# Feed forward with binary weights: up products of one sequence beside down products of the one before, norms two ahead

### Which function is being tuned?

```python
def _binarize(w):
    alpha = mean(abs(w), axis=1, keepdims=True)
    return alpha * sign(w)

h = layernorm(x) * (1 + scale) + shift          # x: 8 x 512 x 128
y = gelu(h @ _binarize(w1).T + b1)              # w1: 512 x 128
y = y @ _binarize(w2).T + b2                    # w2: 128 x 512
x = x + gate * y
```

### Which lines change?

- The class Binary now holds the raw weights, and latent_attention issues their loads.
- The block of binarise is gone; its steps stand at the head of feed_forward's block, with the transposes going through the banks of the up products.
- On TensorE the up products of sequence s+1 alternate, quarter by quarter, with the down products of sequence s; the transposes of sequence s+2 stand ahead of them.
- On ScalarE the modulation of s+2 stands ahead of the gelus of s+1. On VectorE the norm of s+3 stands ahead of the finish of s-1 and the low part of s+2. On GpSimd the reciprocal root of s+3 stands ahead of the gate products of s.
- The loops over sequences are unrolled. The router's inputs are a scope of their own, closed ahead of the experts' raw weights.

```diff
@@ -1193,13 +1193,18 @@
 
     def __init__(self, m):
 
-        self.h_hi, self.h_lo = m.sb("moe_h_hi", [P, B, N], F32R), m.sb("moe_h_lo", [P, B, N], F32R)
-        self.logits, self.weights = m.sb("moe_logits", [P, TILES, E_ALL]), m.sb("moe_weights", [P, TILES, E_ALL])
-        self.gate_hi, self.gate_lo, self.up_hi, self.up_lo = (
-            m.sb("moe_" + n, [P, UNITS, P], F32R) for n in ("gate_hi", "gate_lo", "up_hi", "up_lo"))
+        self.weights = m.sb("moe_weights", [P, TILES, E_ALL])
         self.down = m.sb("moe_down", [P, UNITS, P])
         self.y_shared = m.sb("moe_y_shared", [P, B, T, D])
         self.products = m.sb("moe_product", [P, B, DYN_UNITS, N])
+
+    def inputs(self, m):
+
+
+        self.h_hi, self.h_lo = m.sb("moe_h_hi", [P, B, N], F32R), m.sb("moe_h_lo", [P, B, N], F32R)
+        self.logits = m.sb("moe_logits", [P, TILES, E_ALL])
+        self.gate_hi, self.gate_lo, self.up_hi, self.up_lo = (
+            m.sb("moe_" + n, [P, UNITS, P], F32R) for n in ("gate_hi", "gate_lo", "up_hi", "up_lo"))
 
     def product(self, s, u):
         return self.products[:, s, u, :]
@@ -1507,7 +1512,7 @@
-def latent_attention(nc, a, k, w):
+def latent_attention(nc, a, k, w, binary):
@@ -1550,6 +1555,10 @@
...
+            @block.sync
+            def _(eng):
+                binary.load(eng, a)
@@ -1901,98 +1910,48 @@
-        self.sign1T = m.sb("b_sign1T", [P, Q1, P], F32R)
-        self.sign2T = m.sb("b_sign2T", [P, Q1, D])
-        self.alpha1, self.b1 = m.sb("b_alpha1", [P, Q1]), m.sb("b_b1", [P, Q1])
-        self.alpha2, self.b2 = m.sb("b_alpha2", [P, D]), m.sb("b_b2", [P, D])
-
-
-def binarise(nc, a, k, w):
...
-                eng.dma_start(w1[:, :, :], a["L1_ffn_w1"].rearrange("(q p) d -> p q d", p=P)).then_inc(in_done, 16)
-                eng.dma_start(w2[:, :], a["L1_ffn_w2"]).then_inc(in_done, 16)
-                eng.dma_start(b1_rows[:, :], a["L1_ffn_b1"].rearrange("(q p) -> q p", p=P)).then_inc(in_done, 16)
-                eng.dma_start(w.b2[:, :], a["L1_ffn_b2"].partition_broadcast(P)).then_inc(in_done, 16)
...
+        self.w1, self.w2, self.b1_rows = m.sb("z_w1", [P, Q1, D]), m.sb("z_w2", [P, HID]), m.sb("z_b1_rows", [Q1, P])
+        self.b2 = m.sb("b_b2", [P, D])
+        self.in_done = m.sem("z_in")
+
+    def load(self, eng, a):
+        eng.dma_start(self.w1[:, :, :], a["L1_ffn_w1"].rearrange("(q p) d -> p q d", p=P)).then_inc(self.in_done, 16)
+        eng.dma_start(self.w2[:, :], a["L1_ffn_w2"]).then_inc(self.in_done, 16)
+        eng.dma_start(self.b1_rows[:, :], a["L1_ffn_b1"].rearrange("(q p) -> q p", p=P)).then_inc(self.in_done, 16)
+        eng.dma_start(self.b2[:, :], a["L1_ffn_b2"].partition_broadcast(P)).then_inc(self.in_done, 16)
+
+
+def feed_forward(nc, a, k, w, out):
+
+
     with ExitStack() as stack:
         m = Memory(nc, stack)
-        w1, w2, b1_rows = m.sb("z_w1", [P, Q1, D]), m.sb("z_w2", [P, HID]), m.sb("z_b1_rows", [Q1, P])
+        norm = Norm(m, k, 1, SB, CB)
+        sign1T, sign2T = m.sb("b_sign1T", [P, Q1, P], F32R), m.sb("b_sign2T", [P, Q1, D])
+        alpha1, b1, alpha2 = m.sb("b_alpha1", [P, Q1]), m.sb("b_b1", [P, Q1]), m.sb("b_alpha2", [P, D])
         sign1, sign2 = m.sb("z_sign1", [P, Q1, D]), m.sb("z_sign2", [P, HID])
...
-        ps_1, ps_2, ps_b, ps_a = (m.ps("z_ps_" + n) for n in ("1", "2", "b", "a"))
...
+        ps_b = m.ps("z_ps_b")
...
@@ -2001,71 +1960,133 @@
             def _(eng):
                 norm.pool_setup(eng)
                 norm.pool_rstd(eng, 0, 0)
-
-                def body(s, nxt, p):
-                    if nxt is not None:
-                        norm.pool_rstd(eng, nxt, 1 - p)
-                    eng.wait_ge(scaled_done, s)
-                    eng.tensor_tensor(gate_alpha[:, p, :], w.alpha2[:, :], k.gates[:, s, 3, :], ALU.mult)
+                eng.memset(ones[:, :], 1.0).then_inc(ones_done, 1)
+                norm.pool_rstd(eng, 1, 1)
+                norm.pool_rstd(eng, 2, 0)
+                eng.wait_ge(alpha2_done, 1)
+                for s in range(B):
+                    p = s % 2
+                    if s + 3 < B:
+                        norm.pool_rstd(eng, s + 3, 1 - p)
+                    if s >= 2:
+                        eng.wait_ge(scaled_done, s - 1)
+                    eng.tensor_tensor(gate_alpha[:, p, :], alpha2[:, :], k.gates[:, s, 3, :], ALU.mult)
                     eng.tensor_tensor(gate_b2[:, p, :], w.b2[:, :], k.gates[:, s, 3, :], ALU.mult).then_inc(gates_done, 1)
                     eng.wait_ge(gates_done, s + 1)
                     eng.wait_ge(norm.xn_done, s + 1)
                     eng.tensor_tensor(k.x[:, s, :, :], k.x[:, s, :, :],
                                       gate_b2[:, p, :].unsqueeze(1).to_broadcast([P, T, D]), ALU.add).then_inc(pre_done, 1)
 
-                one_ahead(eng, body)
-
             @block.tensor
             def _(eng):
-                norm.tensor_turn(eng, ps_h, 0, 0)
-
-                def body(s, nxt, p):
+                def turn(s):
+                    eng.wait_ge(h_done, s)
+                    norm.tensor_turn(eng, ps_h, s, s % 2)
+
+                def up(s, q):
+                    if q == 0:
+                        eng.wait_ge(hi_done, s + 1)
+                        eng.wait_ge(lo_done, s + 1)
+                    if s > 0:
+                        eng.wait_ge(gelu_done, (s - 1) * Q1 + q + 1)
+                    eng.matmul(ps_up[q][:, :], sign1T[:, q, :], h_hi[:, s % 2, :], start=True, stop=False)
+                    eng.matmul(ps_up[q][:, :], sign1T[:, q, :], h_lo[:, s % 2, :], start=False, stop=True).then_inc(up_done, 1)
+
+                def down(s, q):
+                    eng.wait_ge(gelu_done, s * Q1 + q + 1)
+                    if q == 0 and s >= 2:
+                        eng.wait_ge(scaled_done, s - 1)
+                    for t in range(T):
+                        last = eng.matmul(ps_y[s % 2][:, t * P:(t + 1) * P], hidden[:, s % 2, q, t * P:(t + 1) * P], sign2T[:, q, :],
+                                          start=(q == 0 and t == 0), stop=(q == Q1 - 1), skip_group_check=True)
+                    if q == Q1 - 1:
+                        last.then_inc(y_done, 1)
+
+                eng.wait_ge(signs_done, 1)
+                for q in range(Q1):
+                    last = eng.transpose(ps_up[0][:, q * P:(q + 1) * P], sign1[:, q, :], k.ident[:, :])
+                last.then_inc(sign_turned, 1)
+                eng.wait_ge(signs_done, 2)
+                for q in range(Q1):
+                    last = eng.transpose(ps_up[1][:, q * P:(q + 1) * P], sign2[:, q * P:(q + 1) * P], k.ident[:, :])
+                last.then_inc(sign_turned, 1)
+                eng.transpose(ps_b[:, 0:Q1], w.b1_rows[:, :], k.ident[0:Q1, 0:Q1]).then_inc(sign_turned, 1)
+                turn(0)
+                eng.wait_ge(signs_kept, 3)
+                eng.wait_ge(diag_done, 1)
+                eng.wait_ge(ones_done, 1)
+                eng.matmul(ps_b[:, P:P + D], ones[:, :], diag[:, :], start=True, stop=True).then_inc(spread, 1)
+                for q in range(Q1):
+                    up(0, q)
+                turn(1)
+                for s in range(B):
+                    if s + 2 < B:
+                        turn(s + 2)
+                    for q in range(Q1):
+                        down(s, q)
+                        if s + 1 < B:
+                            up(s + 1, q)
+
+            @block.scalar
+            def _(eng):
+                eng.wait_ge(w.in_done, 64)
+                eng.activation(flat(sign1), flat(w.w1), ACT.Sign).then_inc(signs_done, 1)
+                eng.activation(sign2[:, :], w.w2[:, :], ACT.Sign).then_inc(signs_done, 1)
+                eng.activation(flat(size1), flat(w.w1), ACT.Abs).then_inc(sizes_done, 1)
+                eng.activation(size2[:, :], w.w2[:, :], ACT.Abs).then_inc(sizes_done, 1)
+                eng.wait_ge(sign_turned, 1)
+                eng.activation(flat(sign1T), ps_up[0][:, :], ACT.Copy).then_inc(signs_kept, 1)
+                eng.wait_ge(sign_turned, 2)
+                eng.activation(flat(sign2T), ps_up[1][:, :], ACT.Copy).then_inc(signs_kept, 1)
+                eng.wait_ge(sign_turned, 3)
+                eng.activation(b1[:, :], ps_b[:, 0:Q1], ACT.Copy).then_inc(signs_kept, 1)
+
+                def modulate(s):
+                    if s >= 2:
+                        eng.wait_ge(lo_done, s - 1)
+                    norm.scalar_modulate(eng, ps_h, hT[:, s % 2, :], s).then_inc(h_done, 1)
+                    eng.wait_ge(h_done, s + 1)
+                    if s >= 2:
+                        eng.wait_ge(up_done, (s - 1) * Q1)
+                    eng.activation(h_hi[:, s % 2, :], hT[:, s % 2, :], ACT.Copy).then_inc(hi_done, 1)
+
+                def gelu(s, q):
+                    eng.wait_ge(up_done, s * Q1 + q + 1)
+                    if s >= 2:
+                        eng.wait_ge(y_done, s - 1)
+                    if q == 0 and s == 0:
```

(161 more changed lines are left out.)

### What does the profiler show before the change?

How to read it: one execution, slowest core, us unless ns; L and a number is a source line. 1 busy time by engine, 2 the same in 40 slices (tenths; PEclk the granted TensorE clock), 3 DMA queues, 4 the chain that set the end, 5 groups by cost and what they waited for, 6 DMA issues and landing times. The chain is left out here.

```text
span 960.6 us, 15327 instructions
## 1 busy us (share of the span) xinstructions
PE 806.2 (84%) x4850; PEld 537.7 (56%) x4850; DVE 616.5 (64%) x1399; ACT 461.8 (48%) x838; POOL 472.3 (49%) x469
## 2 busy tenths in 40 slices
PE   2788888989669988795889999999999999882776
PEld 2355555656458866694446455555565656332665
DVE  4266566776458586483566787787878777433564
ACT  0434444444134377330237575756666666531553
POOL 7333223332124387453008494949485858680343
PEclk9989899999869999896669999999999999996899
DMA  6311111111010000200000000000000000000011
GB/s 228 100 32 34 35 44 44 44 46 44 2 50 2 4 1 1 61 1 1 1 1 1 2 1 2 1 2 0 1 0 1 1 2 1 2 0 26 11 34 44
DMA packets 24660, 21.69 MB, mean 23 GB/s; under 512 B 6338, under 2 KB 19377, under 8 KB 24346
## 3 DMA queue, kind: packets, MB, share of 16 engines
q1 hardware_dynamic: 24218, 20.83, 8.0%
q0 software_dynamic: 384, 0.13, 0.1%
HBM read 10.31 MB, written 2.11 MB: 13 GB/s over the span
## 5 line engine op out<-in xcount | busy, mean ns | idle before, releaser
L1862 DVE TENSOR_REDUCE a_top<-a_ps_m 128x1 f32<-128x512 f32 x256 | 166.9, 666 | 60.5 <-PE a_ps_m L1641 59.9
L1780 ACT ACTIVATE a_expo<-a_ps_s 128x512 f32<-128x512 f32 x256 | 149.5, 603 | 77.0 <-PE a_ps_s L1651 72.7
L1592 POOL TENSOR_TENSOR a_expo_sum<-a_expo_sum,a_expo 128x512 f32<-128x512 f32 x112 | 146.7, 1310 | 17.1 <-ACT a_expo L1780 6.1
L646 DVE TENSOR_TENSOR masked<-ps_e,causal 128x512 f32<-128x512 f32 x128 | 86.1, 684 | 52.1 <-PE ps_e L400 51.8
L1641 PE MATMUL a_ps_m<-a_key_hi,a_q_hi 128*128 128x512 f32 x256 | 109.2, 431 | 11.8 <-DVE a_top L1862 8.8
L1650 PE MATMUL a_ps_s<-a_q_both,a_key_hi 128*128 128x512 f32 x256 | 112.5, 439 | 1.9 <-ACT a_expo L1780 0.6
L1592 POOL TENSOR_TENSOR a_expo_sum<-a_expo 128x512 f32<-128x512 f32 x56 | 72.0, 1286 | 71.7 <-ACT a_expo L1780 71.7
L1651 PE MATMUL a_ps_s<-a_q_hi,a_key_lo 128*128 128x512 f32 x256 | 102.7, 401 | 0.0
L1831 DVE RECIPROCAL a_inverse<-a_total 128x64 f32<-128x64 f32 x128 | 66.5, 532 | 24.5 <-ACT a_total L1769 24.5
L400 PE MATMUL ps_e<-q_heads,k_stack 128*128 128x512 f32 x128 | 62.3, 547 | 23.5 <-DMA q_heads<-q_stack 19.9
L1650 PEld LDWEIGHTS a_ps_s<-a_q_both,a_key_hi 128*128 128x128 f32 x256 | 49.1, 192 | 56.0 <-ACT a_expo L1780 40.0
(11 more groups left out here) (350 smaller groups left out, 1763.2 us busy)
## 6 DMA issues: line engine op xcount, KB each, us to landing
q_heads<-q_stack SPq DMA_DIRECT2D x128, 64.0 KB, 2.0
x<-in_L_attn_x_dram SPq DMA_DIRECT2D x8, 256.0 KB, 2.8
gates<-gate_scratch SPq DMA_DIRECT2D x1, 2048.0 KB, 6.9
out_dram<-x SPq DMA_DIRECT2D x8, 256.0 KB, 2.3
spread_raw<-in_spread_dram SPq DMA_DIRECT2D x1, 1024.0 KB, 6.9
wmod<-in_L_wmod_dram SPq DMA_DIRECT2D x2, 384.0 KB, 3.4
f_wo<-in_L_attn_W_O_dram SPq DMA_DIRECT2D x1, 512.0 KB
z_w<-in_L_ffn_w_dram SPq DMA_DIRECT2D x2, 256.0 KB
```

The costliest lines, as they stand in the source:

```text
L646: eng.tensor_tensor(masked[:, n % MASKED, :].rearrange("p (j n) -> p j n", j=J0), ps_e[n % 2][:, :].rearrange("p (j n) -> p j n", j=J0), c ...
L1592: eng.tensor_tensor(expo_sum[:, h % RING, :], expo[:, h % RING, 0, :] if t == 1 else expo_sum[:, h % RING, :], expo[:, h % RING, t, :], AL ...
L1780: eng.activation(expo[:, h % RING, t, :], ps_s[n % 2][:, :], ACT.Exp, scale=SCALE).then_inc(expo_done, 1)
L1862: eng.tensor_reduce(top[:, n:n + 1], ps_m[n % 2][:, :], AX.X, ALU.max).then_inc(top_done, 1)
```

### What were the times without the change?

| | before |
|---|---|
| median of 3 runs | 966.1 us (962.11 to 966.5) |
| the profiled execution's own time | 962.49 us |
| its span | 960.6 us |
| busy share of PE, DVE, ACT, POOL | 84%, 64%, 48%, 49% |
| mean granted TensorE clock | 0.917 of full speed |
| instructions | 15327 |

### What was expected?

A latency chain between engines, not an engine, was taken to bound the kernel where the change acts. From 966.1 us, 6.6 less for the front and 9 less for the steps gave about 950.5 us, range 943 to 957.

### Did it help?

The edit saved 1.2% of the run time.

| | before | after |
|---|---|---|
| median | 964.11 us (4 runs, 960.98 to 966.5) | 951.4 us (4 runs, 950.7 to 954.23) |
| ratio | | 0.9884, 95% interval 0.9851 to 0.9916 |
| the profiled execution's own time | 962.49 us | 951.17 us |
| its span | 960.6 us | 949.3 us |
| busy share of PE, DVE, ACT, POOL | 84%, 64%, 48%, 49% | 85%, 65%, 49%, 50% |

The account below looks back on a forecast made before the run.

Parts of the forecast that it names:

- The front: Start of the feed forward: up products begin near 885 instead of 891.8 us, 6 to 7 us less, all on the path.
- The reasons: At the front: load hidden, one block boundary gone, first norm beside the signs; reciprocal root near 879 us, normalised rows near 880.
- The steps: From one sequence to the next: products no longer wait for their own sequence's norm; seven steps 4 to 13 us less, likely 9.
- The forecast of 7.6 us a step while norms remain: Steps with norms still to do: VectorE's work and GpSimd's gate products beside the normalisation give 7.6 us; 6.3 at best.
- 2.5 was forecast: Normalisation beside GpSimd's gate products, as in the old second sequence: 2.51 us instead of about 1.1.
- the forecast 6.2 us of TensorE's own work: Floor of a step once products stop waiting for their own sequence's norm: PE's busy 6.2 us a sequence.
- likely 9: Expected saving in us over the seven steps, within a range of 4 to 13.
- the bounds: Savings of 4 and 13 us over the seven steps, with 6.3 us a step at best and 7.6 while norms remain.
- the tail behind the last down product stays: End of the kernel: the time behind the last down product was taken as unchanged.
- A step of 9.6 us: Rival in the steps: VectorE's 8.2 us chain plus 1.4 collision; seven steps add 10, ending near 969 us; slower: 0.02.

### Why was the prediction right, and the term that it left out?

**The cause.** The kernel went from 964.11 to 951.4 us for two reasons, both in the last stage, from the end of the latent attention to the end of the span, which took 86.6 us before and 73.5 after. The front alone (weights loaded early and binarised inside the feed forward's block) shortened the stage by 7.1 us. The new order of the sequences alone, with its unrolled loops, shortened it by 5.2, in an execution whose weight load took 0.9 us longer than before. The sum, 12.2, is nearly the 13.0 of the whole change.

**The front, forecast 6 to 7 us.** It was 6.75: the first up product came 17.7 us behind the latent attention before and 11.0 after. The reasons also held. The reciprocal root was expected near 879 us and normalised rows near 880; they ended at 880.6 and 881.7 in an execution whose stage began 1.7 us later. With the early load as the only change, 4.8 of those microseconds were gained, so the wait for the load was the larger share, and merging the two blocks, so that the first norm runs beside the binarising, the smaller. The second norm ahead of the first low part cost some of it back: with the front alone and the old order the first up product came 9.5 us behind the latent attention.

**The steps, forecast 9 us less over seven steps.** They took 9.5 less (47.9 us from the first sequence's first up product to the last's, 57.4 before). The forecast of 7.6 us a step while norms remain, as VectorE's own round and the collision of GpSimd's gate products with the normalisation, matches the 7.3, 7.7 and 7.6 us of the fourth to sixth steps, and the normalisation took 2.4 us where 2.5 was forecast. With these products left out from the third sequence on, it took 1.11 us and those steps 6.0 to 6.4, around the forecast 6.2 us of TensorE's own work. The sum hit for another reason than its parts. Norms remain beside six of the seven steps, and six at 7.6 and one at 6.3 would have been only 5.5 less than the measured 57.4; the "likely 9" was a value between the bounds and not worked out. The first three steps were quicker than 7.6, 6.5 to 6.7, although in the second and third the normalisation was as long (2.4 us), because VectorE has no finish to do in its first rounds and so runs ahead: such a round took 6.0 us, and one with a finish 7.3. The last step took 5.4, with no transposes left on TensorE. That these made up the 9 is luck.

**The step that failed: "the tail behind the last down product stays", taken as all there is at the end.** That tail nearly stayed (5.7 and 6.3 us). But a pipeline that is filled must be emptied. From the last sequence's first up product to its finish it now takes 8.4 us, before 5.7, as three quarters of the previous sequence's down products lie between its up products. This 2.7 us belongs to the sum and was missing in it. With it the sequences gained 6.9 and not 9.5, and the stage 13.0 where the forecast had 15.6. That the median still came out at 951.4 beside 950.5 is in part luck, as the median of the kernel before was 966.1 us when the forecast was made and 964.11 beside the result; measured from there, 15.6 less would have been 948.5.

**The rivals.** A step of 9.6 us, from the old chain with a collision added, did not come, as the old step already held a collision of its own: the low part took 1.8 us beside GpSimd and 0.7 with the products left out, and the step fell from 8.2 to 7.1. The change moved that collision from the low part to the normalisation rather than adding one. Unrolled loops in the old order took 1.2 us off the stage and no measurable time off the whole, so they are not the main cause. The new order with its loops kept was not run.

### What carries over to other kernels?

When a step is pipelined deeper, add up three things apart: what the front gains, the new step times the number of steps, and what it costs to fill and to empty the pipeline; here emptying took back 2.7 of 9.5 us. The first steps can be shorter than the steady one, as work that comes late in the round (here the finish) is not there yet. Look at what each operation of a secondary engine will run beside after a reorder: the same GpSimd work cost 1.1 us a step in one place and 1.3 in another, and leaving it out of most sequences gained nearly as much in the old order (4.9 us of the stage) as the new order did by itself (5.2). A wait that is taken off a front uncovers the next one: the early load gained 4.8 of the 5.3 us that the signs had waited, and with the blocks merged GpSimd's semaphore clears came into the path.

### What did the runs show of the hardware?

- Giving back semaphores has a price once nothing hides it: GpSimd cleared one every 0.07 us for 2.7 us, and its first operation came 3.1 us behind the latent attention in the kernels before and after alike.
- A VectorE operation of 0.69 us with two SBUF inputs took 1.8 us when it started together with a 1.27 us GpSimd operation, and four normalisations of together 1.11 us took 2.43 beside three GpSimd operations that ran for 2.2 us, most of it in a single one that took 1.43. GpSimd's own operations kept their 0.46 and 1.27 us there, so in these places VectorE paid alone. It also goes the other way: in the kernel before, GpSimd's first gate product took 0.95 us and not 0.46 where it began 0.06 us behind a VectorE addition of 0.69 us:

```profile
912.96 0.95 POOL L2009 TENSOR_TENSOR d_gate_alpha<-b_alpha,gates 128x128 f32<-128x128 f32 x1 [1.95 <-DVE d_scaled L2071]
```

- In the front of the changed kernel TensorE mostly waited (busy 2.27 of 6.00 us from 876 us on, then 1.41 of 4.70), and its granted clock was 0.50 (1.2 GHz). Over the first 2.9 us of up products, in which it was busy throughout, the clock was still 0.51, and in the second to fourth step it was 1.00 (2.4 GHz). So the first step had a mean of 0.78 here and of 0.71 in the kernel before.
- The point at which the stage begins scattered by 10.9 us over eight profiled executions. With that, the ratios of whole times carried intervals of 0.3 to 0.6%, and effects of 1 to 5 us could be told only from the stage.
